# Other steps for the scalar chains, finished rows, Gram products, weight scaling and row loads in a fused feed-forward, attention, feed-forward kernel

## The chip, the cores and the metric

The kernel runs on one core of one Trainium2 chip. The metric is the device time of one execution in microseconds, lower is better. One execution was also recorded by the hardware profiler; its rows are quoted below. Instructions go to five engines with in-order queues of their own: TensorE (PE, with weight loads as PEld), VectorE (DVE), ScalarE (ACT), GpSimd (POOL) and SyncE (SP), which here issues DMAs. They meet only at semaphores.

## The reference

The input is 2 x 2048 rows of 512 numbers. Three blocks follow each other: a feed-forward block, an attention-like block and the same feed-forward block again.

```python
def bitlinear(x, w):                       # rows normalized and quantized, weights ternary
    xn = layer_norm(x)
    x_hat = xn + stop_gradient(absmax_quant(xn) - xn)
    w_hat = w + stop_gradient(ternarize_weights(w) - w)
    return einsum('bsd,od->bso', x_hat, w_hat)

def ffn(x, w_fc, w_proj):                  # 512 -> 2048 -> 512
    return bitlinear(gelu(bitlinear(x, w_fc)), w_proj)

def attn(x, W, b):
    q, k, v = split(x @ W + b, 3)
    qn = q / norm(q, axis=1)               # over the 2048 rows of a batch
    kn = k / norm(k, axis=1)
    return qn * sum(kn * v, axis=1)

x = x + 0.5 * ffn(_layernorm(x), w_fc, w_proj)
x = x + attn(_layernorm(x), W, b)
x = x + 0.5 * ffn(_layernorm(x), w_fc, w_proj)
```

The norms and sums over the rows of a batch need only the Gram matrix of the normalized rows and their column sums, so k and v are never formed. Only q is multiplied out.

## The kernel before

**Tiles and steps.** A tile is 512 rows, in four blocks of 128 (`SUB = 4`). There are 16 tiles (`2 * NT`, n from 0): tiles 0 to 7 are the first feed-forward block over all rows, tiles 8 to 15 the second. Each tile has 16 steps (`STEPS`, s from 0). One step makes a quarter of the hidden layer for one row block, and multiplies an earlier one with the second weight. X holds all rows in SBUF.

**Two matrix products on TensorE.** `fc` (L567) is the first product. From tile 1 on it uses a Strassen scheme: four steps make seven products of 2 x 2 blocks, into the banks H, HY and HG. The sums that it needs are VectorE's: `seed_c12` (L1076, written into HG in the last step of each group of four) and `make_c22` (L1082, in the first step of the next). The first product of a group waits for `c12_seeded`. `proj` (L618) is the second product; it runs 6 steps behind (`LAG`) into the banks A, two row blocks at a time.

**The hidden layer.** ScalarE applies gelu (L857), makes the fp16 high half (L865) and the sum of squares (L872), 3 steps behind (`DELAY`). VectorE makes the low half (`hidden`, L1088), SyncE transposes both by DMA (`turn_g`, L322), and `proj` reads them.

**Scalar chains on GpSimd.** Three kinds of chain of small operations on [128, 2] to [128, 8] tiles turn statistics into a scale and an offset per row: `rows_F` (L407 to L421) for the next feed-forward tile, two row blocks at a time; `rows_A` (the same lines) for the attention block, all four row blocks of a tile at once; and `post` (L442 to L454) for the second product's rows. GpSimd also makes the half rows' sums (`sum_rows`, L468 to L473), halves the Gram blocks (`GD`, L490), and issues the loads of rows (`load_x`, L386) and of weight rows (`load_WT`, `load_row`). All of it stands in one in-order queue, in the order in which `tile` of GpSimd's block writes it.

**Rows on VectorE.** `stats_F` takes the statistics of the next tile's rows (L1005 into st) in steps 6 and 13, `row_F` scales them (L1062) in step 8 and, for the second pair, in step 0 of the next tile, and `low_F` (L1068) makes low halves for the transposes `turn_x`. `attention_rows` takes the finished rows' statistics (L1005 into stA), scales them (`row_A`, L1052) in steps 8 and 10, makes low halves (L1040) in steps 10 and 12, and adds the Gram products (`gram_add`). The second product is finished in two parts per row block: `post_rows` (L1096) adds the mean's part, then `post_product` (L1105) reads the bank A, adds it and signals `x_sub`.

**Attention.** In tiles 1 to 8 TensorE makes four Gram products (`gram`, L635) per tile at the steps `G_AT`. In tiles 5 and 6, and again in 9 and 10, `quad` works out the norms and sums of a batch in steps that count through both tiles (r from 0 to 31). From tile 7 to 14 TensorE multiplies four row blocks by the query weights (`q_product`, L654) at the steps `Q_AT`; VectorE adds each to the rows one step later (`q_add_rows`, L1135 to L1139). The query weights are scaled in two halves, on ScalarE (L977) and VectorE (L1476), at the tile and step pairs of `U_AT`.

**What sets the order.** It is written out by hand: on each engine a loop over tiles and steps, with tables of step numbers as above. Nothing is reordered afterwards.

## Time and profile before

| | us |
|---|---|
| median of 3 runs | 1105.36 |
| lowest, highest | 1104.80, 1106.36 |
| the profiled execution | 1105.39 |
| its span in the trace | 1103.6 |
| TensorE busy in it | 1034.4 (94%) |
| VectorE, ScalarE, GpSimd busy | 748.2, 743.5, 470.4 |

The span is what the trace covers; about 1.8 us of the execution lie around it. Matmul rows of 128 x 512 are listed with some 380 ns each, but overlap: in a row of eight they start closer together than that. An idle stretch is printed in brackets at the end of a timeline row, with the instruction that ended it.

### The profile page before, as it was taken

The page shows a single profiled execution, that of the slowest core. Times are in us where ns is not written, and L with a number is a line of the kernel's source. Part 1 is how long each engine was busy: PE and PEld are TensorE (multiplying, and loading weights), DVE is VectorE, ACT ScalarE, POOL GpSimd, SP SyncE. Part 2 cuts the span into 40 slices and gives each one's busy share as a digit, 9 for nine tenths or more (in the row PEclk, how much of TensorE's full clock was granted, in tenths as well). Part 3 has the DMA queues.
Part 4 walks back from the last instruction along what each step waited for, and adds up shares of the span by engine and source line. Part 5 has one row for each costly group of instructions (what it writes and reads, how often), then busy time and mean ns, then how long its engine had stood idle before and what let it go on. Part 6 is the DMA issues. An engine that isn't in the chain of part 4 may idle for free.

```text
span 1103.6 us, 16706 instructions
## 1 busy us (share of the span) xinstructions
PE 1034.4 (94%) x5204; PEld 483.6 (44%) x5204; DVE 748.2 (68%) x1240; ACT 743.5 (67%) x1634; POOL 470.4 (43%) x1174
## 2 busy tenths in 40 slices
PE   2986899898999799999999999999999999999998
PEld 1432344443444344444454444455444444444443
DVE  7985758767675576778767774775776766655643
ACT  6753758576776555669667585565777768675774
POOL 0246746345364643533634354333434343444411
PEclk9998999999999899999999999999999999999999
DMA  9663675598765575565655747567677676675764
GB/s 342 134 101 76 128 158 110 103 167 133 143 110 98 100 149 107 114 114 102 105 101 91 147 92 144 124 135 134 120 129 142 122 138 116 129 144 108 130 123 105
DMA packets 437000, 139.79 MB, mean 127 GB/s; under 512 B 425904, under 2 KB 425904, under 8 KB 436400
## 3 DMA queue, kind: packets, MB, share of 16 engines
q1 hardware_dynamic: 430848, 123.00, 59.4%
q0 software_dynamic: 4512, 15.73, 5.0%
q8 instruction: 41, 0.67, 0.2%
q14 instruction: 47, 0.39, 0.1%
q10 hardware_dynamic: 1552, 0.01, 0.1%
HBM read 25.17 MB, written 8.39 MB: 30 GB/s over the span
## 4 chain that ended last, share of the span: by engine, by line
PE 61%; DVE 13%; POOL 9%; issue 7%; ACT 5%; DMA 4%; SPq 1%; ACTq 0%; DVEq 0%; POOLq 0%
PE A L618 24%; PE H L567 13%; PE S L654 7%; PE HY L567 6%; PE S L635 3%; PE HG L567 3%; DVE scratch L1088 2%; PE SQ L729 2%; DMA X<-x 2%; PE SQ L635 1%; DMA scratch<-scratch 1%; ACT scratch L872 1%; DVE st L1005 1%; DVE X L1096 1%; DVE scratch L1068 1%
## 5 line engine op out<-in xcount | busy, mean ns | idle before, releaser
L618 PE MATMUL A<-wp,scratch 128*128 128x512 fp8e4 x1984 | 468.2, 379 | 8.9 <-DMA scratch<-scratch 8.1
L618 PEld LDWEIGHTS A<-wp,scratch 128*128 128x128 f16 x1984 | 193.4, 98 | 245.2 <-DMA scratch<-scratch 12.2
L1088 DVE SCALAR_TENSOR_TENSOR scratch<-scratch,kap 128x512 f16<-128x512 f32 x256 | 198.6, 778 | 118.1 <-ACT scratch L865 117.1
L567 PE MATMUL H<-wf,xT 128*128 128x512 fp8e4 x960 | 230.9, 383 | 21.8 <-DVE HG L1076 19.6
L865 ACT ACTIVATE scratch<-scratch,kap 128x512 f16<-128x512 f32 x256 | 184.8, 722 | 8.3
L872 ACT ACTIVATE scratch<-scratch 128x512 fp8e4<-128x512 f32 x256 | 157.4, 615 | 0.0
L567 PEld LDWEIGHTS H<-wf,xT 128*128 128x128 f16 x960 | 92.4, 98 | 136.5 <-DVE HG L1076 26.0
L857 ACT ACTIVATE scratch<-scratch,hscale 128x512 f32<-128x512 f32 x60 | 43.2, 720 | 129.3 <-DVE scratch L1082 129.3
L567 PE MATMUL HY<-wf,xT 128*128 128x512 fp8e4 x480 | 123.7, 380 | 0.0
L407 POOL TENSOR_TENSOR pF<-st 128x2 f32<-128x2 f32 x30 | 16.0, 532 | 209.8 <-DVE st L1005 209.8
L857 ACT ACTIVATE scratch<-H,hscale 128x512 f32<-128x512 f32 x76 | 51.7, 680 | 66.7 <-PE H L567 60.7
L857 ACT ACTIVATE scratch<-HY,hscale 128x512 f32<-128x512 f32 x60 | 41.0, 684 | 73.8 <-PE HY L567 73.8
L654 PE MATMUL S<-U,qT 128*128 128x512 f16 x384 | 88.1, 379 | 0.0
L1082 DVE TENSOR_TENSOR scratch<-H,E 128x512 f32<-128x512 f32 x60 | 41.3, 689 | 47.0 <-PE H L567 46.9
L833 ACT ACTIVATE scratch<-scratch 128x512 f16<-128x512 f32 (+1 forms) x90 | 61.7, 686 | 16.4 <-DVE scratch L1062 13.1
L1068 DVE TENSOR_TENSOR scratch<-scratch 128x512 f16<-128x512 f32 (+1 forms) x90 | 70.7, 785 | 3.0 <-ACT scratch L833 3.0
L567 PEld LDWEIGHTS HY<-wf,xT 128*128 128x128 f16 x480 | 47.2, 98 | 56.3 <-issue 1.7
L442 POOL TENSOR_TENSOR g_half<-g_tot 128x8 f32<-128x8 f32 x32 | 8.1, 253 | 147.6 <-ACT scratch L872 147.5
L468 POOL TENSOR_TENSOR scratch<-scratch 128x256 f32<-128x256 f32 x30 | 24.0, 802 | 94.7 <-DVE scratch L1062 94.6
L1096 DVE SCALAR_TENSOR_TENSOR X<-Tsum,nmc,X 128x512 f32<-128x512 f32 x64 | 45.2, 747 | 28.1 <-POOL nmc L454 27.9
L857 ACT ACTIVATE scratch<-HG,hscale 128x512 f32<-128x512 f32 x60 | 41.0, 683 | 32.6 <-PE HG L567 32.6
L567 PE MATMUL HG<-wf,xT 128*128 128x512 fp8e4 x240 | 61.6, 379 | 0.0
(246 smaller groups left out, 1470.5 us busy)
## 6 DMA issues: line engine op xcount, KB each, us to landing
out<-X SPq DMA_DIRECT2D x32, 256.0 KB, 2.6
X<-x POOLq DMA_DIRECT2D x14, 512.0 KB, 5.1
X<-wfT SPq DMA_DIRECT2D x4, 1024.0 KB, 10.3
scratch<-scratch SPq DMA_TRANSPOSE x256, 3.3
qT<-WT POOLq DMA_DIRECT2D x12, 256.0 KB, 3.6
Gacc<-WT POOLq DMA_DIRECT2D x12, 256.0 KB, 3.4
X<-wpT SPq DMA_DIRECT2D x2, 1024.0 KB, 16.2
scratch<-wpT SPq DMA_DIRECT2D x2, 1024.0 KB, 16.3
```

Source lines behind the costliest of these rows:

```text
L567: last = nc.tensor.matmul(dst[:], xT_block(G // 2, rows, h, c), wf[:, G % 2, block, c, :], start=start and c == 0 and h == 0, stop=False, ...
L618: last = nc.tensor.matmul(A_of(u)[:], GT[:, Q % T_RING, 4 * h + f, :], wp[:, 4 * j + f, :], start=(first and f == 0 and h == 0), stop=(las ...
L635: last = nc.tensor.matmul(g[:, 0:w], hlA[:, l, s, m * P:(m + 1) * P], hlA[:, r, s, m * P:m * P + w], start=(s == 0 and i == 0), stop=(s == ...
L654: last = nc.tensor.matmul(S0[:], qT[:, DC * l + c, s * P:(s + 1) * P], U[:, 0, r, c, :], start=(c == 0 and i == 0), stop=(c == DC - 1 and ...
L833: nc.scalar.activation(hl_part(i, 0), fv[:, at:at + w], ACT.Copy).then_inc(ln_hi["F"], 1)
L857: nc.scalar.activation(gf[:, Q % G_RING, :], src, ACT.Gelu, scale=hscale[:, 0:1], accum_out=g_sum[:, n % 2, i, j:j + 1]).then_inc(gelu_don ...
L865: nc.scalar.activation(GP[:, Q % P_RING, 0:D], gf[:, Q % G_RING, :], ACT.Copy, scale=kap[:, 0:1]).then_inc(hi_done, 1)
L872: nc.scalar.activation(dump, gf[:, Q % G_RING, :], ACT.Square, saturate=False, accum_out=g_sq[:, n % 2, i, j:j + 1]).then_inc(sq_done, 1)
L1068: V.tensor_tensor(hl_part(i, 1), fv[:, at:at + w], hl_part(i, 0), ALU.subtract).then_inc(ln_lo["F"], 1)
L1082: V.tensor_tensor(gf[:, Q % G_RING, :], H[G % 2][:], E5[:], ALU.add).then_inc(c22_made, 1)
L1088: V.scalar_tensor_tensor(g[:, D:2 * D], gf[:, Q % G_RING, :], kap[:, 0:1], g[:, 0:D], ALU.mult, ALU.subtract).then_inc(lo_done, 1)
L1096: V.scalar_tensor_tensor(X[:, row, :], Tsum[:], nmc[:, i:i + 1], X[:, row, :], ALU.mult, ALU.add).then_inc(x_pre, 1)
```

## The change

The work is the same; other steps and another order in the queues are used.

- **Statistics and chains.** `stats_F` moves from steps 6 and 13 to 4 and 10 in tile 0, to 2 and 10 in tiles without query products, to 4 and 12 in the others. `rows_A` becomes two chains of two row blocks; in tiles 2 to 6 the scaling `row_A` moves from steps 8 and 10 to 4 and 9.
- **Finished rows.** `post_product` now comes first and signals `a_read`, for which TensorE's next use of the bank waits; `post_row` follows, at the same step or later, and signals `x_sub`.
- **Gram products** go from steps 13, 14, 15, 15 to 12, 13, 14, 15 in tiles 2 to 6, and to 14, 14, 15, 15 in tile 1. Query products go from steps 2, 5, 8, 11 to 0, 2, 7, 10.
- **Weight scaling** lies wholly in tile 3, with the high and the low half at different steps.
- **Loads.** Both row loads of a tile are issued at the head of GpSimd's tile, two tiles ahead; the four loads of `load_WT` stand there too in tile 1. The halvings `GD` go from the middle to the end of tiles 5 and 9. Two stores per tile move to the next tile.

The core of the diff (the calls in the tile loops follow these tables):

```diff
-        Q_AT = (2, 5, 8, 11)
-        G_AT = (13, 14, 15)
-        U_AT = ((2, 15), (3, 3), (3, 7), (3, 11))
+        Q_AT = (0, 2, 7, 10)
+        Q_ADD = (1, 3, 8, 11)
+        Q_ROW, Q_LOW = (1, 2, 5, 6), (2, 3, 6, 7)
+        U_HIGH, U_LOW, U_TURN = (2, 7, 11, 13), (3, 9, 13, 14), (4, 10, 14, 15)
+        U_TILE = 3
+
+        class Attention:
+
+
+            def __init__(self, n):
+                if n == 1:
+                    self.row, self.high, self.low = (9, 11), (10, 12), (11, 13)
+                    self.gram, self.add = (14, 14, 15, 15), (15, 15, 16, 16)
+                elif n < NT - 1:
+                    self.row, self.high, self.low = (4, 9), (6, 10), (7, 11)
+                    self.gram, self.add = (12, 13, 14, 15), (13, 14, 15, 16)
+                else:
+                    self.row, self.high, self.low = (8, 10), (9, 11), (10, 12)
+                    self.gram, self.add = (13, 14, 15, 15), (14, 15, 16, 16)
...
-                    if n > 0 and s in (2, 3, 4):
-                        turn_x(2 * n - 1, s - 2)
+                    if n > 0 and s in (2, 4, 5):
+                        turn_x(2 * n - 1, (2, 4, 5).index(s))
...
-                    if n >= NT and s == 15:
-                        store(SUB * n)
-                        store(SUB * n + 1)
+                    if n > NT and s in (1, 2):
+                        store(SUB * (n - 1) + s - 1)
...
 
-            def rows_A(k):
-                pool.wait_ge(ln_stat["A"], SUB * (k + 1))
-                scale_and_bias(stA[:], pA[:], 1.0, EPS_LN, XS, False, rA[:, SUB * k:SUB * (k + 1)],
-                               nbA[:, SUB * k:SUB * (k + 1)], rows_A_ready)
+            def rows_A(k, a, b):
+
+                pool.wait_ge(ln_stat["A"], SUB * k + b)
+                scale_and_bias(stA[:, a:b], pA[:, :, a:b], 1.0, EPS_LN, XS, False, rA[:, SUB * k + a:SUB * k + b],
...
             def tile(n, gram, nxt):
+                o, r = quad_of(n, 0)
+                if n < NT - 2:
+                    if n == NT - 4:
+                        pool.wait_ge(u_lo, 8)
+                    load_x(2 * (n + 2))
+                    load_x(2 * (n + 2) + 1)
+                if n == 1:
+                    for c in range(4):
+                        load_WT(c)
                 sum_rows(2 * n - 1)
                 if n == 1:
                     post(0)
-                o, r = quad_of(n, 0)
+                elif gram:
+                    rows_A(n - 1, 0, 2)
...
                 if r == 0:
                     pool.wait_ge(g_lo, DC * (o + 1))
-                    for h in range(2):
-                        for c in range(DC):
-                            last = nc.gpsimd.tensor_scalar(GD[o][:, h, c, :], GH[o][:, h, c, c * P:(c + 1) * P],
-                                                           0.5, None, ALU.mult)
-                    last.then_inc(gd_ready, 1)
...
-                if n < NT - 1:
-                    load_x(2 * (n + 1) + 1)
                 if nxt:
                     rows_F(2 * n + 1)
                 if gram:
-                    rows_A(n - 1)
...
+                    for h in range(2):
+                        for c in range(DC):
+                            last = nc.gpsimd.tensor_scalar(GD[o][:, h, c, :], GH[o][:, h, c, c * P:(c + 1) * P],
+                                                           0.5, None, ALU.mult)
+                    last.then_inc(gd_ready, 1)
...
             pool.wait_ge(tern_p, 2)
             load_x(4)
+            load_x(5)
             rows_F(1)
             sum_rows(0)
+            rows_F(2)
             pool.wait_ge(tern_p, 4)
             nc.gpsimd.memset(hlA[:, 0, :, D:D + 2], 1.0).then_inc(one_set, 1)
             nc.gpsimd.memset(hlA[:, 1, :, D:D + 2], 0.0).then_inc(one_set, 1)
-            rows_F(2)
...
                 if first and n > 0:
-                    pe.wait_ge(x_sub, u - 3 if u < 6 else u - 1)
+                    pe.wait_ge(a_read, u - 3 if u < 6 else u - 1)
...
                     wait(dve, ln_lo["Q"], SUB * (k - (NT - 2) + 2) if k >= NT - 2 else 0)
-                    dve.wait_ge(rows_A_ready, k + 1)
                 else:
                     dve.wait_ge(ln_lo["A"], SUB * k + s - 1)
+                dve.wait_ge(rows_A_ready, SUB * k + (2 if s < 2 else SUB))
...
-            def post_rows(n, pair):
-
-                dve.wait_ge(post_ready, 2 * n + pair + 1)
-                for i in (2 * pair, 2 * pair + 1):
-                    row = SUB * (n % NT) + i
-                    V.scalar_tensor_tensor(X[:, row, :], Tsum[:], nmc[:, i:i + 1], X[:, row, :],
-                                           ALU.mult, ALU.add).then_inc(x_pre, 1)
-
             def post_product(n, i):
+
+                row = SUB * (n % NT) + i
+                dve.wait_ge(post_ready, 2 * n + i // 2 + 1)
+                dve.wait_ge(proj_done, STEPS - SUB + i + 1 if n == 0 else STEPS * n + 8 * (i // 2) + 7 + i % 2)
+                V.scalar_tensor_tensor(X[:, row, :], A_of(SUB * n + i)[:], cP[:, i:i + 1], X[:, row, :],
+                                       ALU.mult, ALU.add).then_inc(a_read, 1)
+
+            def post_row(n, i):
+
+                row = SUB * (n % NT) + i
+                dve.wait_ge(a_read, SUB * n + i + 1)
+                V.scalar_tensor_tensor(X[:, row, :], Tsum[:], nmc[:, i:i + 1], X[:, row, :],
+                                       ALU.mult, ALU.add).then_inc(x_sub, 1)
...
 
                 K = 2 * n
-                if s == 6:
+                if s == (4 if with_q or n == 0 else 2):
                     stats_F(n, 0, with_q)
                 if s == 8:
                     row_F(K)
                 if s in (10, 11, 12):
                     low_F(K, s - 10)
...
-                k = n - 1
-                for i in ({5: (0, 1, 2), 6: (3,)} if n == 1 else {0: (0, 1), 5: (2,), 6: (3,)}).get(s, ()):
+                k, at = n - 1, Attention(n)
+                for i in ({6: (0, 1), 7: (2, 3)} if n == 1 else {1: (0, 1), 6: (2, 3)}).get(s, ()):
                     dve.wait_ge(x_sub, SUB * k + i + 1)
                     ln_stats("A", k, i, SUB * k + i)
-                if s == 8:
-                    row_A(k, 0)
-                    row_A(k, 1)
-                if s == 10:
-                    ln_low("A", k, 0, hlA)
-                    ln_low("A", k, 1, hlA)
-                    row_A(k, 2)
-                    row_A(k, 3)
-                if s == 12:
-                    ln_low("A", k, 2, hlA)
-                    ln_low("A", k, 3, hlA)
-                if s in (14, 15):
-                    gram_add(n, s - 14)
+                if s in at.low:
+                    i = 2 * at.low.index(s)
+                    ln_low("A", k, i, hlA)
+                    ln_low("A", k, i + 1, hlA)
+                if s in at.row:
+                    i = 2 * at.row.index(s)
+                    row_A(k, i)
+                    row_A(k, i + 1)
+                for m in range(DC):
+                    if at.add[m] == s:
+                        gram_add(n, m)
...
+            def finished(n, s):
+
+                if n == 1:
+                    for i in {4: (0,), 5: (1, 2), 6: (3,)}.get(s, ()):
+                        post_product(0, i)
+                    for i in {5: (0,), 6: (1, 2, 3)}.get(s, ()):
+                        post_row(0, i)
+                elif s in (5, 6):
+                    post_product(n - 1, s - 3)
+                    post_row(n - 1, s - 3)
+                if s in (13, 14):
+                    post_product(n, s - 13)
+                if s == 15:
+                    post_row(n, 0)
+                    post_row(n, 1)
 
             def tile(n, with_gram, with_q, nxt, hooks=None, next_q=True):
```

How it moves the instructions. Line numbers of the changed file differ: L1103 there is the gelu low half (L1088 before), L1020 the statistics (L1005), L1077 the scaled rows (L1062), L1067 the attention scaling (L1052), L1091 the seed (L1076), L1097 C22 (L1082), L1083 the low halves (L1068), L1118 and L1111 the row sums and the bank reads (L1096, L1105).

VectorE from step 13 of tile 0 to step 3 of tile 1, before; wf rows are the weight blocks, Tsum a column sum:

```order
L1005 BN_STATS st<-X 128x6 x2
L1088 SCALAR_TENSOR_TENSOR scratch<-scratch,kap 128x512
L1285 TENSOR_TENSOR wf<-wf 128x1024
L1287 TENSOR_TENSOR wf<-wf 128x1024
L1088 SCALAR_TENSOR_TENSOR scratch<-scratch,kap 128x512
L1449 COPY Tsum<-HG 128x512
L1291 TENSOR_TENSOR wf<-wf 128x1024
L1292 TENSOR_TENSOR wf<-wf 128x1024
L1062 TENSOR_SCALAR scratch<-X,rf,nbF 128x512 x2
L1096 SCALAR_TENSOR_TENSOR X<-Tsum,nmc,X 128x512 x2
L1068 TENSOR_TENSOR scratch<-scratch 128x512
L1076 TENSOR_TENSOR HG<-H,E 128x512
```

And now, from the copy of Tsum on:

```order
L1480 COPY Tsum<-HG 128x512
L1077 TENSOR_SCALAR scratch<-X,rf,nbF 128x512 x2
L1317 TENSOR_TENSOR wf<-wf 128x1024
L1318 TENSOR_TENSOR wf<-wf 128x1024
L1083 TENSOR_TENSOR scratch<-scratch 128x512
L1020 BN_STATS st<-X 128x6 x2
L1091 TENSOR_TENSOR HG<-H,E 128x512
L1103 SCALAR_TENSOR_TENSOR scratch<-scratch,kap 128x512
L1097 TENSOR_TENSOR scratch<-H,E 128x512
```

The pair of row sums (L1096) no longer stands ahead of the seed, and the scaled rows stand ahead of the last weight blocks.

VectorE in steps 10 and 11 of tile 0, now; the statistics of the second pair stand here, ahead of a ternary piece (L1403, L1405):

```order
L1103 SCALAR_TENSOR_TENSOR scratch<-scratch,kap 128x512
L1083 TENSOR_TENSOR scratch<-scratch 128x512
L1020 BN_STATS st<-X 128x6 x2
L1103 SCALAR_TENSOR_TENSOR scratch<-scratch,kap 128x512
L1403 TENSOR_SCALAR SB<-scratch,theta 128x2048
L1405 SCALAR_TENSOR_TENSOR wp<-scratch,theta,SB 128x2048
L1083 TENSOR_TENSOR scratch<-scratch 128x512
```

They stood three steps later, behind the weight blocks.

GpSimd in tile 5, before: the end of a `post` chain, the halvings, two weight row loads, one row load, and the next `rows_F`:

```order
L454 TENSOR_TENSOR nmc<-pP,cP 128x2
L490 TENSOR_SCALAR muT<-scratch 128x128 x8
L531 DMA qT<-WT 128x512 x2
L386 DMA X<-x 128x2x512
L407 TENSOR_TENSOR pF<-st 128x2
```

GpSimd at the head of tile 4, now: the end of `rows_F`, both row loads of tile 6, the half rows' sums, and the first chain for two attention blocks:

```order
L439 TENSOR_TENSOR nbF<-pF,rf 128x2
L404 DMA X<-x 128x2x512 x2
L487 TENSOR_TENSOR scratch<-scratch 128x256
L489 TENSOR_TENSOR scratch<-scratch 128x256
L490 TENSOR_TENSOR scratch<-scratch 128x256
L492 TENSOR_TENSOR scratch<-scratch 128x256
L425 TENSOR_TENSOR pA<-stA 128x2
```

The load that stood behind the halvings in tile 5 is now issued a tile ahead.

VectorE in tile 2 around the attention scaling, before (steps 7 to 10):

```order
L1076 TENSOR_TENSOR HG<-H,E 128x512
L1454 TENSOR_REDUCE acol<-X 128x4
L1088 SCALAR_TENSOR_TENSOR scratch<-scratch,kap 128x512
L1082 TENSOR_TENSOR scratch<-H,E 128x512
L1062 TENSOR_SCALAR scratch<-X,rf,nbF 128x512 x2
L1052 TENSOR_SCALAR scratch<-X,rA,nbA 128x512 x2
L1088 SCALAR_TENSOR_TENSOR scratch<-scratch,kap 128x512 x2
L1068 TENSOR_TENSOR scratch<-scratch 128x512
L1040 TENSOR_TENSOR scratch<-scratch 128x512 x2
L1052 TENSOR_SCALAR scratch<-X,rA,nbA 128x512 x2
```

And now (steps 3 to 5):

```order
L1091 TENSOR_TENSOR HG<-H,E 128x512
L1485 TENSOR_REDUCE acol<-X 128x2
L1103 SCALAR_TENSOR_TENSOR scratch<-scratch,kap 128x512
L1097 TENSOR_TENSOR scratch<-H,E 128x512
L1083 TENSOR_TENSOR scratch<-scratch 128x512
L1067 TENSOR_SCALAR scratch<-X,rA,nbA 128x512 x2
L1103 SCALAR_TENSOR_TENSOR scratch<-scratch,kap 128x512
L1111 SCALAR_TENSOR_TENSOR X<-A,cP,X 128x512
L1118 SCALAR_TENSOR_TENSOR X<-Tsum,nmc,X 128x512
```

The scaling of the first two blocks stood behind that of the next tile's rows and now stands four steps ahead of it.

## Rows read from the trace of the kernel before

**Rows 1.** The page: busy us, share, instructions; a group (busy, mean ns).

```profile
PE 1034.4 (94%) x5204; PEld 483.6 (44%) x5204; DVE 748.2 (68%) x1240; ACT 743.5 (67%) x1634; POOL 470.4 (43%) x1174
...
L1088 DVE SCALAR_TENSOR_TENSOR scratch<-scratch,kap 128x512 f16<-128x512 f32 x256 | 198.6, 778 | 118.1 <-ACT scratch L865 117.1
```

**Rows 2.** Waits of TensorE: who for whom, us in total, times, longest.

```profile
PE H L567 <- DVE HG L1076: 19.6, 7, 10.7
PE S L762 <- DVE scratch L1035: 15.7, 1, 15.7
PE A L618 <- DMA scratch<-scratch: 8.1, 7, 2.9
PE S L635 <- issue: 4.6, 5, 1.5
```

**Rows 3.** TensorE in one late stretch: us, busy, granted clock, DMA share, GB/s.

```profile
780.00:845.00 65.00, 64.86 (x310) 1.00 0.74 132
```

**Rows 4.** Timeline of TensorE, tile 1: start, length, instructions, idle before.

```profile
79.11 1.02 PE L567 MATMUL H<-wf,xT 128*128 128x512 fp8e4 x4 [1.21 <-DMA xT<-scratch]
...
100.34 3.60 PE L567 MATMUL H<-wf,xT 128*128 128x512 fp8e4 x8 [10.71 <-DVE HG L1076]
103.72 1.28 PE L567 MATMUL HY<-wf,xT 128*128 128x512 fp8e4 x4
...
109.16 1.89 PE L567 MATMUL H<-wf,xT 128*128 128x512 fp8e4 x8
110.89 1.89 PE L618 MATMUL A<-wp,scratch 128*128 128x512 fp8e4 x8
```

**Rows 5.** Timeline of VectorE, end of tile 0 and start of tile 1.

```profile
77.94 1.28 DVE L1005 BATCH_NORM_STATS2 st<-X 128x6 f32<-128x512 f32 x2
...
88.54 1.00 DVE L1062 TENSOR_SCALAR scratch<-X,rf,nbF 128x512 f32<-128x512 f32 x2 [2.62 <-POOL nbF L421]
97.66 1.42 DVE L1096 SCALAR_TENSOR_TENSOR X<-Tsum,nmc,X 128x512 f32<-128x512 f32 x2 [8.12 <-POOL nmc L454]
...
99.59 0.69 DVE L1076 TENSOR_TENSOR HG<-H,E 128x512 f32<-128x512 f32 x1
```

**Rows 6.** Timeline of GpSimd, the first operation of a chain.

```profile
79.30 1.76 POOL L407 TENSOR_TENSOR pF<-st 128x2 f32<-128x2 f32 x1 [8.53 <-DVE st L1005]
```

**Rows 7.** TensorE in one stretch of the first gap, columns as in rows 3.

```profile
94.00:96.00 2.00, 0.00 (x0) 0.50 0.00 0
```

**Rows 8.** L386, issue (ns min/median/max); L322, transposes issued from 262 to 268.

```profile
L386 POOL DMA_DIRECT2D X<-x x14: 724/815/950, 28.3 to 441.6; - x14
...
DMA to landing us min/median/max: 6.5/7.3/8.1
```

**Rows 9.** Timeline of VectorE, tile 5.

```profile
370.19 1.29 DVE L1005 BATCH_NORM_STATS2 st<-X 128x6 f32<-128x512 f32 x2 [5.83 <-DMA X<-x]
```

**Rows 10.** Timeline of GpSimd, tile 5.

```profile
357.62 5.42 POOL L490 TENSOR_SCALAR muT<-scratch 128x128 f16<-128x128 f16 x8
...
364.17 0.74 POOL L386 DMA_DIRECT2D X<-x  x1
```

**Rows 11.** Timeline of TensorE, gaps in tiles 2 and 5.

```profile
189.84 1.90 PE L618 MATMUL A<-wp,scratch 128*128 128x512 fp8e4 x8 [1.27 <-DMA scratch<-scratch]
...
214.09 0.85 PE L635 MATMUL SQ<-scratch 128*128 128x129 f16 x12 [1.78 <-DVE Gacc L1124]
...
373.39 3.59 PE L567 MATMUL H<-wf,xT 128*128 128x512 fp8e4 x8 [5.96 <-DVE HG L1076]
```

**Rows 12.** Waits of VectorE, columns as in rows 2.

```profile
DVE muT L1135 <- PE S L654: 29.0, 17, 3.0
...
DVE scratch L1052 <- POOL nbA L421: 24.6, 8, 3.1
```

**Rows 13.** Timeline of VectorE, start of tile 7.

```profile
495.74 0.68 DVE L1488 COPY SB<-SQ 128x512 f32<-128x512 f32 x1
```

**Rows 14.** Timeline of TensorE, start of tile 7.

```profile
497.21 1.03 PE L567 MATMUL HG<-wf,xT 128*128 128x512 fp8e4 x4
```

137 lines of the change are left out of this document (61 added, 76 removed).

## The prediction

> **What bounds the kernel now.** Read the busy line of the page first: TensorE is busy 1034.4 of the 1103.6 us span [rows 1]. The kernel is bound by it, the change removes no matmul, and the most that any reordering can give back is the 69.2 us in which TensorE idles. Of these 15.7 are one wait at the very start [rows 2], where the change touches nothing. So the question is what ends the other gaps. The table of waits of TensorE answers it: 19.6 us, in 7 gaps, wait for the seed of block C12 (the sum into HG, L1076 on VectorE), 8.1 us wait for a transposed gelu block (L618), and 4.6 us precede the first Gram product (L635), where the profile names no releaser. The late tiles have next to nothing to give: from 780 to 845 us TensorE is busy 64.86 of 65 [rows 3]. What can be won lies in tiles 1 to 6.
>
> **Start of tile 1: the 10.71 us gap.** TensorE starts tile 1 at 79.11 and stands still before 100.34 [rows 4]. VectorE, which seeds at 99.59, shows why [rows 5]. The statistics of rows 2 and 3 of tile 1 are taken at 77.94, in step 13 of tile 0. GpSimd turns them into scales in a chain of 14 small operations that starts at 79.30 [rows 6] and ends at 88.5, when VectorE's scaled rows start. Behind these stands, in step 2, the pair of row sums (L1096) that waits another 8.12 us for the scales of the finished rows, and behind that the seed of step 3, which needs none of it. In the changed order the statistics are taken in step 10 of tile 0, ahead of a ternary piece and two weight blocks, so the chain runs some 12 us earlier and ends near 76. The row sums move behind the bank reads, to steps 5 and 6. The seed then waits for no scalar chain. I count the gap as gone. Its restart goes too: from 94 us on, with the engine idle since 89.6, the granted clock is 0.50, the lower of its two levels (1.2 GHz) [rows 7], and the first eight matmuls take 3.60 us and the next four 1.28, where the same groups take 1.89 and 1.02 at full clock [rows 4]. That is 1.71 + 0.26 = 1.97 us. Gross gain 10.71 + 1.97 = 12.68.
>
> What takes the place of it. (a) The pair of statistics, 1.28 us [rows 5], now stands ahead of the third piece of the transposed rows, for which tile 1's first product waits: 1.3 us. (b) The chain for rows 0 and 1 of tile 1 starts after one load more (0.8 us each, [rows 8]) and VectorE already waited for that chain in tile 0: 0.8 us. (c) GpSimd now issues six loads of 512 KB in a row near 76 us, just when the last transposes of tile 0 are under way. A gelu transpose lands in about 3.3 us in quiet stretches and took 6.5 to 8.1 beside a single load [rows 8]; this bounds the delay from 0 to 4.9 us. I take 2.5. (d) With 1.3 + 0.8 + 2.5 the idle stretch ahead of tile 1 grows to over 5 us, longer than the 4.4 us after which the clock fell there, so I count one slow restart, 1.97 (bounds 0 and 1.97). (e) In steps 4 to 7 VectorE has four bank reads, four row sums, four statistics, one C22, two low halves and four gelu low halves before the second seed: about 14.4 us at 0.65 to 0.8 us each ([rows 1], L1088, and [rows 5]) against 60 matmuls for TensorE in four steps. Eight matmuls start 110.89 - 109.16 = 1.73 us apart [rows 4], so 60 take 12.96. VectorE starts with some lead; I count 1.0 (0 to 2). Together 1.28 + 0.8 + 2.5 + 1.97 + 1.0 = 7.55 of cost, from 2.1 to 10.95. **Net 5.1 us, from 1.7 to 10.6.**
>
> **Tile 5: the 5.96 us gap.** VectorE waits 5.83 us for a load at 370.19 [rows 9]. It was issued only at 364.17, behind eight halvings (5.42 us) and two other loads on GpSimd's queue [rows 10]. Behind that wait stands the seed, and TensorE resumes at 373.39 with the same slow first group, 3.59 us [rows 11]. Now both loads of a tile are issued a whole tile ahead, and the halvings move to the end of the tile. They are needed by the fifth of the eight term products, in step 3 of the next tile; the last row load before them needs a term of step 14, so 5.4 us of halving end about when tile 6 begins: covered. If the cover failed, the sums of tile 6's first rows would be up to 4 us late. Gross 5.96 + 1.97 = 7.9. VectorE gets the rows' scaling and the diagonal (L1156) into the same step 4, so a new gap of 0 to 1.5 us at the next seed is possible; I take 1.0. **Net 6.9.**
>
> **The attention scales, tiles 1 to 6.** VectorE waits 24.6 us in 8 waits, 3.1 us each, for the attention scales of four row blocks [rows 12], because GpSimd starts that chain only after the one for the next tile's rows. Every gelu low half behind it, and its transpose, comes 3 us late. The gaps of TensorE at 189.84 and like it [rows 11] follow. Their gross worth is the 8.1 and 4.6 us of [rows 2]: 12.7 us. With two chains of two blocks each, the first is ready before step 4 and the second before step 9. The chains add ten operations per tile on GpSimd, which has the time: it is past them before the gelu sums that the next chain needs. But in tiles 7 and 8 the scaling keeps steps 8 and 10, and not every gap has only this cause. I take **10.0, from 5.0 to 12.7.**
>
> **Gram products and weight scaling.** At 214.09 the last Gram product waits 1.78 us for a bank [rows 11]: two products stood in step 15, and VectorE had been held by the weight scaling in the same step. One product per step and the low half one or two steps behind its high half remove that; **1.5, from 0 to 1.8.** The scaling's own instructions are the same ones, moved into tile 3.
>
> **Loads elsewhere.** In four tiles two loads now start together near step 12, beside transposes that have 3 to 6 us of slack there because Gram products lengthen the steps. A load pair costs 0 to 1 us each time: **minus 0.5, from 0 to minus 4.** The Trainium skill, SBUF — State Buffer, section "SBUF: two separate sides", warns of something else: while VectorE holds the port pair that it shares with GpSimd, GpSimd cannot write the descriptors of its DMAs. By that rule the six loads at 76 us, which run beside VectorE's block sums, would be issued late. The trace does not agree so far: its 14 row loads took 0.72 to 0.95 us each to issue [rows 8], whatever VectorE did.
>
> **Tiles 6 to 15.** The query product goes from steps 2, 5, 8, 11 to 0, 2, 7, 10. VectorE waits 29.0 us for such products now [rows 12]; most of it costs nothing, since TensorE is full. In tile 7 the first product needs the copied scale rows; the second copy starts at 495.74 and takes 0.68 [rows 13], and the product could start with the group at 497.21 [rows 14]: 0.8 us of room. Stores, finished rows and statistics move by a step or two. **0, from minus 4 to plus 3.** The tail keeps its order but for one row sum: under 0.3 us.
>
> **Sum.** 5.1 + 6.9 + 10.0 + 1.5 - 0.5 + 0 = 23.0 us off the span: 1103.6 - 23.0 = 1080.6. The profiled execution took 1105.39, 1.8 more than its span, and the median of the runs is 1105.36, the same. So **1082.4 us, rounded to 1082.** All bounds at their best give 10.6 + 7.9 + 12.7 + 1.8 + 3 = 36.0, or 1069; all at their worst 1.7 + 6.4 + 5.0 + 0 - 4 - 4 = 5.1, or 1100.
>
> **Rivals.** *The scales arrive no earlier.* GpSimd's queue is in order, and the second chain stands behind the chains of the finished rows and of the next tile. If it is still late at step 9, VectorE waits as before and the 10.0 shrinks to about 1: 1091. For it: GpSimd's operations stretch next to VectorE's (the 14 that begin in rows 6 take 9 us). Against: the next tile's statistics now come in step 2, so GpSimd never waits for them.
>
> *The burst of loads eats the first gain.* All of (a) to (e) at their upper bounds, and the next transposes late too: the start gives nothing or costs a little, 1105.4 - 18 = 1087. A variant: each of the six issues is held for one instruction of VectorE as long as the statistics of rows 5, 1.3 us. That makes 7.8 us of lateness for the sums of tile 1, of which about 5 would reach TensorE: also near 1087. The page of the Trainium skill named above would have it so; I give that variant 0.04.
>
> *The query products hurt, and the kernel gets slower.* In the eight tiles from 7 to 14 VectorE's three operations on the first query product now stand in step 1, ahead of the seed of step 3; before, they stood behind it. VectorE reaches the seed about 12.2 us into the tile, and TensorE wants it at 12.96 + 2 x 2.6 = 18.2. So the order hurts only if VectorE runs more than 6 us late there. It would then delay each seed by what exceeds 6 us; at 10 us late, 4 us in eight tiles are 32, against 23 won: 1114. Against it: the steps that lengthen VectorE's queue lengthen TensorE's as well, and nothing in rows 3 shows such lateness.
>
> *Nothing happens.* Each removed wait uncovers another at the same place, the low half's gelu for one: 1105.
>
> **How the numbers follow.** My forecast case, 1069 to 1096, gets 0.68. The late scales get 0.12, the burst 0.06 and its port variant 0.04, nothing 0.04, and slower 0.06. A measurement of this kernel tells about 0.2% (2.2 us) from no change. Faster by more than that: 0.68 + 0.12 + 0.06 + 0.04 = 0.90; within it 0.04; slower 0.06. The three faster rivals lie inside the range from 1069 to 1096, which leaves out the two last cases and the far end of the bounds.
>
> **What would show it.** In the profile of the changed kernel: no gap of TensorE over 3 us after tile 1's first product; a gap of 4 to 8 us ahead of that product (near 80 us) if (c) and (d) hold; waits for the attention scales under 5 us in total instead of 24.6; no wait of the statistics for a load after the first tile; TensorE's busy time unchanged at 1034 and its idle time near 46. I am wrong if new gaps stand ahead of seeds in tiles 7 to 14, or if waits for transposes (L618 of before) grow over 10 us.

## The result, and the profile after

The changed kernel takes 1070.64 us (median of 4 runs, 1069.62 to 1071.12) against 1105.08 (1104.58 to 1106.36) before: a ratio of 0.9685, with an interval from 0.9669 to 0.9702. It is 34.4 us faster. The forecast was 1082 with a range from 1069 to 1096, so the time lies in the range, near its lower end. One of the four executions of c2_loads_stats_att below took 1833 us at a granted clock of 0.56; it is left out of that kernel's figures.

The busy line of the page of after, to be held against [rows 1], and then its waits of TensorE, against [rows 2]:

```profile
PE 1030.9 (96%) x5204; PEld 486.7 (46%) x5204; DVE 752.6 (70%) x1242; ACT 742.8 (70%) x1634; POOL 535.7 (50%) x1244
```

```profile
PE SQ L636 <- DMA scratch<-scratch: 4.0, 1, 4.0
PE SQ L755 <- DVE scratch L1220: 2.1, 1, 2.1
...
PE H L585 <- DVE HG L1091: 1.4, 3, 0.5
```

TensorE idles 1068.7 - 1030.9 = 37.8 us instead of 69.2. Waits for seeds fell from 19.6 to 1.4, those for transposes from 8.1 to 4.0, and those of the first Gram product, 4.6, are gone. The rest of the gain is TensorE's busy time, 3.5 us less: fewer groups ran at the lower clock behind a gap.

TensorE's idle time by tile, summed from the brackets of its timeline, shows where (a tile runs from its first product to that of the next; us):

| kernel | tile 1 | tiles 2 to 4 | tiles 5, 6 | tiles 7 to 15 |
|---|---|---|---|---|
| before | 14.9 | 11.3 | 10.2 | 6.0 |
| after | 5.9 | 0 | 3.8 | 0.8 |
| b1_loads | 14.1 | 11.4 | 3.0 | 5.7 |
| b2_loads_stats | 14.8 | 10.0 | 2.3 | 5.3 |
| c2_loads_stats_att | 14.9 | 5.6 | 7.9 | 6.4 |
| d1_and_weights | 14.8 | 3.0 | 6.6 | 7.2 |
| a3_one_chain | 7.2 | 4.0 | 2.3 | 1.4 |
| a4_old_q | 7.3 | 0 | 3.5 | 6.9 |
| c4_one_post | 4.4 | 0 | 3.8 | 0.7 |

In time, from the starts of tiles in both traces: up to the start of tile 2 after gains 155.60 - 147.71 = 7.9 us. Tiles 2 to 4 take 189.1 before and 175.7 after: 13.4. Tiles 5 and 6 take 152.5 before, and 148.0 after, of which 2.6 are a query product that now stands ahead of tile 7's first product: 7.1. The rest gives 6.7. Together 35.1; a slightly longer tail takes 0.2 back.

TensorE in tile 1 of after (start, length, instructions, idle before), the counterpart of [rows 4]:

```profile
80.96 1.02 PE L585 MATMUL H<-wf,xT 128*128 128x512 fp8e4 x4 [1.43 <-DMA xT<-scratch]
...
100.61 2.48 PE L636 MATMUL SQ<-wp,scratch 128*128 128x512 fp8e4 x8 [3.95 <-DMA scratch<-scratch]
102.89 3.02 PE L585 MATMUL H<-wf,xT 128*128 128x512 fp8e4 x8
...
110.73 1.90 PE L585 MATMUL H<-wf,xT 128*128 128x512 fp8e4 x8 [0.50 <-DVE HG L1091]
```

The gap of 10.71 us is gone, but tile 1 starts 1.85 us later, and a new gap of 3.95 us stands at 100.61 with 1.7 us of slower groups behind it. The granted clock was 0.94 from 100 to 102 us and 0.50, the lower level, from 102 to 104, so it fell after TensorE had resumed. What led there, from the timeline of VectorE and then that of GpSimd:

```profile
70.05 2.35 DVE L1405 SCALAR_TENSOR_TENSOR wp<-scratch,theta,SB 128x2048 fp8e4<-128x2048 f32 x1
...
90.54 0.68 DVE L1091 TENSOR_TENSOR HG<-H,E 128x512 f32<-128x512 f32 x1
```

```profile
70.15 2.33 POOL L427 TENSOR_SCALAR pF<-pF 128x2 f32<-128x2 f32 x1
...
81.78 1.18 POOL L439 TENSOR_TENSOR nbF<-pF,rf 128x2 f32<-128x2 f32 x1
...
82.99 1.53 POOL L404 DMA_DIRECT2D X<-x  x2
84.52 2.88 POOL L478 DMA_DIRECT2D X<-WT  x4
```

The chain for the second pair of rows did not end near 76 but at 82.9, since its 14 operations took 0.49 to 2.33 us each beside VectorE's work (L427 took 2.33 us; with VectorE idle, at 54.75, it takes 0.22). The six loads follow at 83. The seed that had come at 99.59 [rows 5] now comes at 90.54. It ends at 91.22, and the product that needs it starts at 91.32, so it is just in time.

The gelu transpose that was issued between the loads, in the view of its line from 84 to 88 us, and then the DMA queues from 78 to 102 us (packets, MB, share of time):

```profile
who waited for it (us, times):
  PE SQ L636: 4.0, 1
...
DMA to landing us min/median/max: 15.8/15.8/15.8
```

```profile
q1 hardware_dynamic: 7114, 1.77, 55.8%
q0 software_dynamic: 864, 3.15, 44.6%
```

It was issued at 84.65 and landed at 100.5, as did the last of the six loads (issued at 86.7, 13.8 us to landing).

### The profile page after: what moved, and what is told of

It reads as the page before. It is cut to its first block, busy times and chain, and to the rows that moved or that the text cites. A ratio compares the mean times of both kernels' runs of the same rounds, so it can differ in the third digit from the quotient of the medians.

```text
span 1068.7 us, 16810 instructions
## 1 busy us (share of the span) xinstructions
PE 1030.9 (96%) x5204; PEld 486.7 (46%) x5204; DVE 752.6 (70%) x1242; ACT 742.8 (70%) x1634; POOL 535.7 (50%) x1244
## 4 chain that ended last, share of the span: by engine, by line
PE 82%; DVE 6%; POOL 5%; ACT 3%; issue 3%; DMA 1%; ACTq 0%; SPq 0%; POOLq 0%; DVEq 0%
PE A L636 35%; PE H L585 18%; PE HY L585 9%; PE S L672 8%; PE HG L585 4%; PE S L653 3%; PE SQ L747 2%; PE SQ L653 1%; DVE scratch L1103 1%; PE SQ L759 1%; PE H L577 1%; DVE wp L1405 1%; DVE SB L1403 1%; ACT scratch L890 1%; PE SQ L755 1%
## 5 line engine op out<-in xcount | busy, mean ns | idle before, releaser
L1103 DVE SCALAR_TENSOR_TENSOR scratch<-scratch,kap 128x512 f16<-128x512 f32 x256 | 196.7, 770 | 133.0 <-ACT scratch L883 132.2
L1083 DVE TENSOR_TENSOR scratch<-scratch 128x512 f16<-128x512 f32 (+1 forms) x90 | 72.6, 806 | 8.2 <-ACT scratch L851 7.7
L1097 DVE TENSOR_TENSOR scratch<-H,E 128x512 f32<-128x512 f32 x60 | 41.3, 689 | 43.3 <-PE H L585 42.1
L851 ACT ACTIVATE scratch<-scratch 128x512 f16<-128x512 f32 (+1 forms) x90 | 61.8, 686 | 14.1 <-DVE scratch L1077 7.6
L672 PEld LDWEIGHTS S<-U,qT 128*128 128x128 f16 x384 | 37.5, 98 | 45.8 <-issue 0.7
L1111 DVE SCALAR_TENSOR_TENSOR X<-A,cP,X 128x512 f32<-128x512 f32 x60 | 44.8, 746 | 12.0 <-POOL nmc L473 6.7
```

The costliest lines, as they stand in the source:

```text
L672: last = nc.tensor.matmul(S0[:], qT[:, DC * l + c, s * P:(s + 1) * P], U[:, 0, r, c, :], start=(c == 0 and i == 0), stop=(c == DC - 1 and ...
L851: nc.scalar.activation(hl_part(i, 0), fv[:, at:at + w], ACT.Copy).then_inc(ln_hi["F"], 1)
L1083: V.tensor_tensor(hl_part(i, 1), fv[:, at:at + w], hl_part(i, 0), ALU.subtract).then_inc(ln_lo["F"], 1)
L1097: V.tensor_tensor(gf[:, Q % G_RING, :], H[G % 2][:], E5[:], ALU.add).then_inc(c22_made, 1)
L1103: V.scalar_tensor_tensor(g[:, D:2 * D], gf[:, Q % G_RING, :], kap[:, 0:1], g[:, 0:D], ALU.mult, ALU.subtract).then_inc(lo_done, 1)
L1111: V.scalar_tensor_tensor(X[:, row, :], A_of(SUB * n + i)[:], cP[:, i:i + 1], X[:, row, :], ALU.mult, ALU.add).then_inc(a_read, 1)
```

## Experiments

All ran beside the kernel before, with medians from 1104.6 to 1106.4 us in these sessions. Intervals are those of the ratio to it. "After" is the changed kernel.

### What makes the gap at 100.61: a1_wt_late and a2_sums_first

a1 is after with this edit (the same pair 2, 3 behind the attention chain):

```diff
-                if n == 1:
-                    for c in range(4):
-                        load_WT(c)
...
                 post(2 * n - 1)
+                if n == 1:
+                    load_WT(0)
+                    load_WT(1)
```

> The changed kernel, with its four loads of weight rows (load_WT) spread over tile 1 again: two after the chain post(1), two after the chain for the attention rows. In the changed kernel TensorE waits 3.95 us at 100.61 for a gelu transpose, and its next two groups run slow (1.7 us more). Theory A, the burst: a transpose that is issued behind a row of loads lands only when they do (issued at 84.65, landed at 100.48, where the last of six loads landed at 100.52). Then, with two loads instead of six there, no transpose of this stretch takes over 7 us, the gap falls under 1.5 us and the slow groups go: 5 us less than the changed kernel, 1065.6. Theory B, ScalarE's queue: ScalarE waits 4.6 us for GpSimd's half row sums, which stand behind the issue of the loads (4.4 us, of which 2.9 go here); by B the gap falls by about 2.9, to 1 us: 1067 to 1068, and it would do so whatever the transposes' landing times are. Theory C, the gap has neither cause: 1070.6, the gap stays at 4.

Measured: 1070.18 (0.9688, 0.9673 to 0.9703), as after. The transposes of the stretch landed in 3.1 to 5.7 us, and the gap at 100.61 was gone, as theory A has it. Theory B is not excluded by this alone. The time did not follow. TensorE, then VectorE, in tile 1 of a1:

```profile
108.77 3.60 PE L588 MATMUL H<-wf,xT 128*128 128x512 fp8e4 x8 [5.25 <-DVE HG L1094]
```

```profile
94.94 0.75 DVE L1114 SCALAR_TENSOR_TENSOR X<-A,cP,X 128x512 f32<-128x512 f32 x1 [2.79 <-POOL nmc L473]
...
100.67 0.75 DVE L1114 SCALAR_TENSOR_TENSOR X<-S,cP,X 128x512 f32<-128x512 f32 x1 [3.05 <-POOL nmc L473]
...
104.19 2.06 DVE L1121 SCALAR_TENSOR_TENSOR X<-Tsum,nmc,X 128x512 f32<-128x512 f32 x3
106.17 1.28 DVE L1023 BATCH_NORM_STATS2 stA<-X 128x6 f32<-128x512 f32 x2
...
108.02 0.69 DVE L1094 TENSOR_TENSOR HG<-H,E 128x512 f32<-128x512 f32 x1
```

The second seed is late on its own account: VectorE waits twice for the scalar chains `post(0)` and `post(1)`, and has row sums and statistics ahead of the seed. In after the transposes' gap hid this.

a2 is after with the half row sums ahead of the loads:

```diff
+                if n == 1:
+                    sum_rows(1)
                 if n < NT - 2:
                     ...
-                sum_rows(2 * n - 1)
+                if n > 1:
+                    sum_rows(2 * n - 1)
```

> The changed kernel, with GpSimd's half row sums (sum_rows(1)) ahead of the six loads at the head of tile 1, which stay together. Theory A, the burst: ScalarE no longer waits 4.6 us, but the six loads still start within 5 us, some 4 us later, and transposes issued among them land when they do, over 10 us after the issue. A gap of 2.5 to 5 us stays, at the same step or one or two later: 1069 to 1072. Theory B, ScalarE's queue behind the issue of the loads: its wait falls under 1 us and the gap goes with it: 1065 to 1066. If both contribute the gap is 1 to 2.5 us: 1067 to 1069.

Measured: 1075.87 (0.9736, 0.9715 to 0.9756), slower than after by 5, which neither theory had. The edit did not free ScalarE as meant: its wait for the half row sums went only from 4.6 to 4.1 us. So the time does not decide between the theories; the landing does. The transpose among the loads was issued at 91.70, behind the two row loads and ahead of the four others, and landed at 110.8, the last load at 110.9. Nothing of ScalarE's queue stands between issue and landing, and a landing after 4 us would have been in time, so the gap is the burst's, and larger than expected. TensorE's timeline, the view of that one transpose, and ScalarE's wait:

```profile
110.90 3.59 PE L639 MATMUL A<-wp,scratch 128*128 128x512 fp8e4 x8 [11.48 <-DMA scratch<-scratch]
```

```profile
DMA to landing us min/median/max: 19.1/19.1/19.1
```

```profile
ACT scratch L854 <- POOL scratch L489: 4.1, 1, 4.1
```

### What the rest of tile 1 lacks: b3_seed_first, b4_both, c4_one_post

b3 is after with three row sums and the statistics of tile 1 behind the seed of step 7:

```diff
-                    for i in {5: (0,), 6: (1, 2, 3)}.get(s, ()):
+                    for i in {5: (0,), 7: (1, 2, 3)}.get(s, ()):
                         post_row(0, i)
...
-                for i in ({6: (0, 1), 7: (2, 3)} if n == 1
+                for i in ({7: (0, 1), 8: (2, 3)} if n == 1
```

> The changed kernel, on VectorE in tile 1 alone: three row sums (post_row) and the attention statistics move from step 6 to 7 and by one step each, behind the seed of step 7. The six loads stay together. With the burst in place the 3.95 us gap at 100.61 comes from transposes and hides the late seed behind it: theory A has no gain, 1070 to 1071, only the gap of 0.50 us at 110.73 goes. If the order on VectorE alone were what tile 1 lacks, 1066.

Measured: 1071.92 (0.9698, 0.9680 to 0.9715). No gain, as expected, but by another path: the gap at the transpose shrank to 2.02 us, and a seed in step 11 then came 3.26 us late (at 123.64).

b4 adds the loads taken apart: `load_x(6)` and `load_x(7)` behind `post(1)`, two loads of weight rows behind `rows_F(3)` and two behind the attention chain.

> b3_seed_first and the loads of tile 1 taken apart: the two row loads behind post(1), two loads of weight rows behind rows_F(3), two behind the attention chain. In a1_wt_late the transposes landed in time and the gap stood in another place: 5.25 us at 108.77 ahead of the second seed, and a slow restart of 1.7, because VectorE's bank reads waited for GpSimd's post chains (ready at 100.6) and three row sums and two statistics (3.3 us) stood ahead of the seed. Theory A: two causes in a row, each hidden by the other. With both removed (1.5 us of load issue ahead of the chains, 3.3 us on VectorE) the gap falls to about 0.5 us and the slow restart goes: 1063 to 1065, below both kernels. Rival B: the next wait follows at once (the attention scales in step 9, or the statistics' rows in step 8), and the time stays at 1069 to 1070.

Measured: 1071.63 (0.9692, 0.9678 to 0.9707). Rival B held: gaps of 2.62 us (seed), 1.33 us (the next rows' transpose) and 0.82 us (seed, behind a wait of 3.69 us for the attention scales) took the place. VectorE's bank reads still waited 3.32 and 3.06 us for GpSimd's chains ahead of them.

c4 shortens that queue. It has b4's loads, the row sums at their place in after, the attention statistics all in step 7, and one chain for the four row blocks of tile 0:

```diff
-                mine = slice(2 * pair, 2 * pair + 2)
+                mine = slice(0, SUB) if n == 0 else slice(2 * pair, 2 * pair + 2)
...
-                tt(nmc[:, mine], m, cP[:, mine], ALU.mult).then_inc(post_ready, 1)
+                tt(nmc[:, mine], m, cP[:, mine], ALU.mult).then_inc(post_ready, 2 if n == 0 else 1)
...
-                post(2 * n - 1)
+                if n > 1:
+                    post(2 * n - 1)
```

> The changed kernel with the loads of tile 1 apart as in b4_both, and one scalar chain for all four row blocks of tile 0 (post(0) and post(1) as one, 14 small operations and 5.8 us less on GpSimd); the attention statistics of tile 1 both in step 7. In b4_both VectorE still waited 3.32 and 3.06 us for the two chains, seeded at 105.65, and the next rows' transposed piece (1.33 us) and the attention scales (3.69 us) followed. Theory A: GpSimd's chains are what bounds tile 1 once the loads are out of the way: VectorE's second wait goes, the seed comes near 103 and the idle time of tile 1 falls from 6.1 to 2 us or less, with no slow restart: 1064 to 1067, below both kernels. Rival B: another wait takes its place again: 1069 to 1071.

Measured: 1066.60 (0.9651, 0.9637 to 0.9666), 4 us below after and the fastest of all; its interval lies below that of after. Its page, TensorE's one gap left in tile 1 behind its start, and the bank read that had waited 3 us, each from its own view:

```profile
PE 1028.1 (97%) x5204; PEld 486.0 (46%) x5204; DVE 751.3 (71%) x1242; ACT 744.1 (70%) x1634; POOL 535.7 (50%) x1229
```

```profile
104.80 1.90 PE L645 MATMUL A<-wp,scratch 128*128 128x512 fp8e4 x8 [2.91 <-DMA scratch<-scratch]
```

```profile
98.55 0.74 DVE L1120 SCALAR_TENSOR_TENSOR X<-S,cP,X 128x512 f32<-128x512 f32 x1
```

The second wait went and no gap of TensorE waits for that seed. The 2.91 us are again a transpose, issued at 98.66 behind two row loads of 96.17 and landed in 6.1 us. So theory A was right in kind, with 4.4 us of idle time left in tile 1 instead of 2.

### What made the gain in tiles 5 and 6, and in 2 to 4: b1, b2, c2, d1, a3

Four kernels add parts to the kernel before, one after the other. b1_loads has the early row loads alone:

```diff
             def tile(n, gram, nxt):
+                if n < NT - 2:
+                    if n == NT - 4:
+                        pool.wait_ge(u_lo, 8)
+                    load_x(2 * (n + 2))
+                    load_x(2 * (n + 2) + 1)
                 sum_rows(2 * n - 1)
```

> The kernel before with one part of the change alone: both row loads of a tile at the head of GpSimd's tile, two tiles ahead, and the sixth load in tile 0 behind the fifth. Everything else stays, the halvings and load_WT too. Theory A, as predicted for tile 5: its gap of 5.96 us goes with its slow restart of 2 us, and other waits for loads with it, but the waits for the attention scales and the gap in tile 1 stay: 7 to 9 us less than before, 1096 to 1098. Rival: the seed in tile 5 is late anyway, through the halvings of 5.4 us ahead of the chains: then the gap only shrinks to 3 us or so and 3 us are won: 1102.

Measured: 1096.00 (0.9908, 0.9891 to 0.9924): 9.5 us. Tile 5 took 6.8 us less, its gap and slow restart gone, tile 6 2.2 us less. Theory A.

b2_loads_stats moves the first pair's statistics:

```diff
-                if s == 6:
+                if s == (6 if with_q or n == 0 else 2):
                     stats_F(n, 0, with_q)
```

> b1_loads and one part more: the statistics of the next tile's first pair in step 2 instead of 6, in tiles 1 to 6. The attention chain is one chain for four row blocks at its old place, the scaled rows in steps 8 and 10. The undoing of the attention part (a3_one_chain) cost only 3.1 us, so most of the waits for attention scales should be won here. Theory A: GpSimd's queue was held by the chain for the next rows, which waited for statistics of step 6; with them in step 2 VectorE's 24.6 us of waits for attention scales fall under 3, and TensorE's transposes' and Gram gaps with them: 9 to 12 us less than b1_loads, about 1086. Rival B: the rest of the change (finished rows' order, weight scaling, Gram steps) is needed for it: under 4 us less than b1_loads.

Measured: 1093.69 (0.9891, 0.9876 to 0.9905), 2.3 us less than b1, though the two intervals overlap. VectorE's waits for the attention scales in b1, then in b2, and the gaps of TensorE that stayed in b2's tile 3 all the same:

```profile
DVE scratch L1052 <- POOL nbA L421: 21.6, 8, 3.1
```

```profile
DVE scratch L1052 <- POOL nbA L421: 9.2, 3, 3.1
```

```profile
254.83 1.90 PE L567 MATMUL H<-wf,xT 128*128 128x512 fp8e4 x8 [1.91 <-DVE HG L1076]
...
264.44 4.44 PE L635 MATMUL S<-scratch 128*128 128x512 f16 x12 [2.54 <-issue]
```

Five of the eight waits went, in tiles 1 to 4 and 6 (tile 5 kept its wait, against what the next expectation says): 12.4 us of VectorE's time. TensorE got 1.4 us of it back in tiles 2 to 4. VectorE did not get free either: its waits for what ScalarE makes (L865, L833, L977) grew by 14.4 us in the same table. Rival B: the wait for the scales, on which the prediction built 10 us, was by itself not what held TensorE.

c2_loads_stats_att adds the two chains, the steps 4 and 9 and the Gram products' steps (the table `Attention` of the diff, in tiles 2 to 6).

> b2_loads_stats and one part more: two chains of two blocks for the attention scales, the scaled rows in steps 4 and 9, and the Gram products in 12, 13, 14, 15, in tiles 2 to 6. From before, loads gave 9.5 us and early statistics 2.3 more, though the waits for attention scales in tiles 2 to 5 went; from the changed kernel, undoing the attention part cost 3.1. TensorE's idle time in tiles 2 to 4 is 10.0 us in b2_loads_stats, 4.0 in a3_one_chain and none in the changed kernel. Theory A: the attention steps and the rest (finished rows' order, weight scaling in one tile) each remove a part of the same lateness of VectorE, so here some 6 to 8 of the 10 us go: 1086 to 1088. Theory B, independent parts: only a3's 3 to 4 us: 1089.5 to 1091. Theory C: nothing without the finished rows' order: 1093 to 1094.

Measured: 1097.20 (0.9928, 0.9908 to 0.9948), 3.5 us slower than b2, which no theory had. Tiles 2 and 4 lost all their idle time (5.1 us), but tile 3 kept 5.6 and tile 6 went from 1.4 to 7.1. In tile 3 VectorE waits for ScalarE's high half of the weights, as it did in b2 (13.5 us). The row of c2's table of waits, and that of before:

```profile
DVE scratch L1490 <- ACT scratch L991: 13.1, 4, 4.6
```

```profile
DVE scratch L1476 <- ACT scratch L977: 11.5, 4, 5.3
```

In tile 6 a term of `quad` waits for a load of weight rows, which GpSimd issues at 415.74, 6.5 us into the tile, behind the new chain for the first two attention blocks. From the timelines of GpSimd, VectorE and TensorE:

```profile
415.29 0.20 POOL L431 TENSOR_TENSOR nbA<-pA,rA 128x2 f32<-128x2 f32 x1
415.74 1.17 POOL L543 DMA_DIRECT2D qT<-WT  x2 [0.25 <-issue]
```

```profile
421.45 0.69 DVE L1209 SCALAR_TENSOR_TENSOR scratch<-SQ,qT 128x512 fp8e4<-128x512 f32 x1 [6.82 <-DMA qT<-WT]
```

```profile
423.88 0.23 PE L750 MATMUL SQ<-muT,U 128*128 128x128 f16 x1 [3.22 <-DVE scratch L1209]
```

d1_and_weights adds the weight scaling at the changed steps:

```diff
-        U_AT = ((2, 15), (3, 3), (3, 7), (3, 11))
+        U_HIGH, U_LOW, U_TURN = (2, 7, 11, 13), (3, 9, 13, 14), (4, 10, 14, 15)
```

> c2_loads_stats_att and one part more: the scaling of the query weights wholly in tile 3 at the changed kernel's steps, the low half on VectorE one or two steps behind its high half on ScalarE (in c2 and before both stood in one step, and VectorE waited 13.1 and 11.5 us in 4 times, up to 5.3). c2 had no idle time of TensorE in tiles 2 and 4, but 5.6 us in tile 3 and 7.1 in tile 6, so it was 3.7 us slower than b2. Theory A: VectorE's wait for the high half is what is left in tile 3; it falls from 13.1 to under 1.5 us, the idle time of tile 3 to under 1: 5 to 6.5 us less than c2, 1091 to 1092.5; tile 6 stays as it is. Theory B: the finished rows (row sums first, each waiting for GpSimd's chain) hold VectorE in tile 3: the wait goes but 3 us or more of TensorE's idle time stay there: 1094.5 to 1096.

Measured: 1091.93 (0.9869, 0.9849 to 0.9889), 5.3 us less than c2, as theory A has it. The wait for the high half is gone from the table of waits; tile 3 takes 6.0 us less and keeps 1.8 us of idle time, at a transpose, where theory A had under 1. Tile 4 gives back 1.5 us, so tiles 2 to 4 gain 4.5. The two profiled executions are only 2.3 us apart, so the size of this step is less certain than its direction.

a3_one_chain comes from the other side: after with the attention part undone (one chain, scaled rows in steps 8 and 10, Gram products in 13, 14, 15, 15).

```diff
-                    self.row, self.high, self.low = (4, 9), (6, 10), (7, 11)
-                    self.gram, self.add = (12, 13, 14, 15), (13, 14, 15, 16)
+                    self.row, self.high, self.low = (8, 10), (9, 11), (10, 12)
+                    self.gram, self.add = (13, 14, 15, 15), (14, 15, 16, 16)
```

> The changed kernel with the attention part undone in tiles 2 to 6: one chain for all four row blocks, at its old place behind rows_F, the scaled rows in steps 8 and 10, the low halves in 10 and 12, the Gram products in 13, 14, 15, 15. The early statistics and loads and the order of the finished rows stay. Theory A, as predicted: the two chains at their steps remove VectorE's waits for the attention scales; without them these waits are back (3 us each, some 15 us in five tiles) and with them the transposes' and Gram products' gaps of TensorE: 10 to 15 us more than the changed kernel, 1081 to 1086. Rival B: the waits went because the statistics of the next tile moved from step 6 to step 2, so that GpSimd reaches the attention chain in time even as one chain; then the waits stay under 1 us each and the time is 1070.6 to 1073 (a bank wait of 1.8 us at the last Gram product may return).

Measured: 1073.71 (0.9717, 0.9699 to 0.9734), only 3.1 us slower. The waits for the attention scales stay at 0.7 us in all: rival B, with a time 0.7 us above its range. What returned is one gap of 1.33 us ahead of a seed in each of tiles 2 to 4, where low halves and scaled rows stand ahead of it:

```profile
185.49 1.90 PE L583 MATMUL H<-wf,xT 128*128 128x512 fp8e4 x8 [1.33 <-DVE HG L1089]
```

Without the first chain at the head of tile 6 its weight rows are issued 1.7 us into the tile instead of 7.9, and after's gap of 2.11 us at 407.60 is gone here. So 3.1 us is a net figure: by the starts of tiles the attention part gives 4.5 us in tiles 2 to 4 and takes 3.1 in tiles 5 and 6.

### Tiles 7 to 14: a4_old_q and c1_old_q_stats

a4 undoes the query steps, and with them the statistics' steps of these tiles:

```diff
-        Q_AT = (0, 2, 7, 10)
-        Q_ADD = (1, 3, 8, 11)
+        Q_AT = (2, 5, 8, 11)
+        Q_ADD = (3, 6, 9, 12)
```

> The changed kernel with the query part undone in tiles 7 to 14: query products at steps 2, 5, 8, 11, added at 3, 6, 9, 12, the query rows scaled at 1, 2, 3, 5 with low halves at 2, 3, 4, 6, and the next tile's statistics at 6 and 13 there. Tiles 7 to 13 gave 6.6 us where the sum had 0. Theory A: these steps made it, since VectorE's three operations for a query product stood next to a seed (gaps of 1.11, 0.45 and 0.30 us ahead of seeds before) and held the finished rows: 4 to 6 us more than the changed kernel, 1075 to 1077. Rival B: the gain in these tiles is the finished rows' order (bank read first), the earlier loads and the split chain, which stay here: 1070.6 to 1072.

Measured: 1077.08 (0.9752, 0.9736 to 0.9768), 6.4 us slower. Tiles 7 to 15 have 6.9 us of idle time, 6.6 of them ahead of seeds. c1 has only the statistics back at steps 6 and 13:

```diff
-                if s == (4 if with_q or n == 0 else 2):
+                if s == (6 if with_q else 4 if n == 0 else 2):
...
-                if s == (12 if with_q else 10):
+                if s == (13 if with_q else 10):
```

> The changed kernel with one half of a4_old_q undone: in tiles 7 to 14 the statistics of the next tile stand in steps 6 and 13 again, while the query products and their additions keep their new steps. a4_old_q cost 6.4 us, with gaps ahead of seeds (2.25 and 1.83 us in tiles 7 and 8, 0.65 in 11 to 13), and VectorE waited 11.4 us in these tiles for the scales of the next tile's rows (none in the changed kernel). Theory A, the scalar chain: the statistics are the cause and the query products have to move only so that the rows are finished in time; then waits for these scales of about 11 us are back, and the time is 1075 to 1077. Theory B, the place of the query products' additions relative to the seeds is the cause: 1070.6 to 1072.

Measured: 1069.87 (0.9680, 0.9666 to 0.9695), the same as after. Theory A falls: the waits for the next rows' scales did not come back either (in after they are 4.0 us, once, in tile 0):

```profile
DVE scratch L1077 <- POOL nbF L439: 4.1, 1, 4.1
```

What is left is the rest of a4's edit: the place of the query products and their additions, theory B, and the steps at which the query rows are scaled (1, 2, 3, 5 in a4, 1, 2, 5, 6 in after), which no run takes apart. That a4 also needs its late statistics is not excluded, since no run has the old query steps with the new statistics. First a4's first tile with such products on VectorE and TensorE, then the same step in after:

```profile
491.12 0.68 DVE L1160 TENSOR_TENSOR muT<-S,SB 128x512 f32<-128x512 f32 x1
...
498.20 0.69 DVE L1091 TENSOR_TENSOR HG<-H,E 128x512 f32<-128x512 f32 x1
```

```profile
498.94 1.25 PE L585 MATMUL H<-wf,xT 128*128 128x512 fp8e4 x5 [2.25 <-DVE HG L1091]
```

```profile
494.14 0.69 DVE L1091 TENSOR_TENSOR HG<-H,E 128x512 f32<-128x512 f32 x1
...
499.80 0.68 DVE L1160 TENSOR_TENSOR muT<-S,SB 128x512 f32<-128x512 f32 x1
```

```profile
495.54 2.75 PE L672 MATMUL S<-U,qT 128*128 128x512 f16 x12
498.12 1.89 PE L585 MATMUL H<-wf,xT 128*128 128x512 fp8e4 x8
```

In a4 (and in before, where TensorE waited 1.11 us at 525.25) the three operations of an addition stand in step 6, ahead of the seed of step 7, and TensorE has done its query product two steps earlier. In after the product of step 7 stands just ahead of the matmuls that need the seed (2.6 us from start to start), and its addition, 2.0 us, behind the seed. The seed gains room on both engines.

## Why the prediction came out as it did

| term | predicted | measured |
|---|---|---|
| start of tile 1 | 5.1 | 4.9 (7.9 to the start of tile 2, less two gaps of tile 1 at 128.66 and 131.48, 2.07 and 0.93 us, that belong to the next term) |
| tile 5 | 6.9 | 7.1 in tiles 5 and 6 |
| attention scales, Gram, weights, loads | 11.0 | 13.4 in tiles 2 to 4 and 3.0 in tile 1: 16.4 |
| tiles 6 to 15 | 0 | 6.7 in tiles 7 to 15 |
| sum | 23.0 | 35.1, less 0.2 in the tail |

**Start of tile 1: right in size, with two places wrong.** The gap of 10.71 us went as argued: ahead of the seed, the scaled rows come 4.3 us earlier and the wait of 8.12 us of the row sums stands elsewhere. No run undoes either of the two, so their shares are read from the trace alone. Costs (a) and (b) came to 1.85 us, 2.1 had been counted, but mostly at other places: 0.66 us ahead of TensorE's group at 60.58 and 0.81 us at a ternary piece (L1405) at 72.45, which the statistics now stand ahead of; at the transposed rows only 0.22. (The eight other kernels with these parts of tile 0 start tile 1 between 79.7 and 81.3 us.) Cost (c) was 3.95 for 2.5 and (d) 1.7 for 1.97, but 20 us later than placed: not ahead of tile 1's first product but at 100.61, since the chain ended at 82.9 and not near 76. The step that failed there is that chain's length: 14.7 us instead of the 9 of [rows 6], since its operations stretched beside VectorE's ternary piece and weight blocks. Cost (e) was 0.5 for 1.0, but only because the transposes' gap hid it: a1 showed it as 5.25 us. Both costs were real, and they do not add up; b4, which treats both, gains nothing, and c4 won 4 us by taking the loads apart and shortening the chains on GpSimd.

**Tile 5: right, with one cost overlooked.** b1 gives the loads 6.8 us there by themselves. The `quad` terms of tile 6 are late by 2.1 us, within the 4 that a failed cover of the halvings was to cost, but by another cause: the first attention chain stands ahead of the weight rows on GpSimd (a3). The prediction counted that queue's operations for the attention scales and not for what stands behind them.

**Attention scales: the size too small, the cause wrong in part.** VectorE's waits fell from 24.6 us to 1.3, as forecast, and the gaps beside them went. The one wait left is in tile 1, where the attention scales are still one chain. But b2 removed most of those waits and TensorE gained 1.4 us. a3 shows that the split is not needed to end them, and that the split and its steps are worth 3.1 us beside the rest. The step that failed is the one from these waits to the gaps of TensorE, the gross 12.7 us: VectorE was late in tiles 2 to 4 for several reasons in one queue, the scales, the place of the scaled rows, and the wait for the weights' high half. The last one stood in the table of waits of before, with 11.5 us in 4 waits, up to 5.3 each, and the prediction gave the weight scaling no more than the 1.78 us Gram gap; d1 measures 5.3 for it by the medians, 4.5 by the starts of tiles 2 to 5. That term of the sum was mis-sized. So was the gross value: 12.7 us left out the slower groups behind some gaps, and the seeds' own gaps in these tiles. How the rest of tiles 2 to 4 divides between the finished rows' order, the later transposes and the other moved steps was not measured one by one: after has no idle time there, d1 has 3.0.

**Tiles 6 to 15: wrong.** The prediction looked at the seed of step 3 alone and found it safe, which it was. The small gaps that were there, 6.0 us in tiles 7 to 15, it took as not to be had. Of these 1.9 us stood ahead of seeds, the others at Gram products, a bank read, a `quad` term and transposes. After keeps 0.8 us of all of them. The query steps are worth 6.4 us by the medians, 5.5 by the starts of tiles 6 and 15, beside the other parts (a4, c1): without them the other parts' gain at the other gaps is lost again at the seeds. What removed each of the other gaps was not taken apart. The rival in which these steps hurt had the sign wrong.

**What the parts give together.** The loads, early statistics, attention and weight parts give 14 us (d1); the whole gives 34. In c2 a part that ended all idle time in two tiles made the kernel slower, since tile 3 stayed late and a new gap came in tile 6. Why tiles 5 and 6 idle 7.9 and 6.6 us in c2 and d1 and only 3.8 in after stays open: all three have the chain ahead of the weight rows.

**Signs named in advance.** No gap over 3 us after tile 1's first product: one of 3.95 came. A gap of 4 to 8 us ahead of that product: 1.43. Waits for attention scales under 5 us: 1.3. No wait of the statistics for a load after the first tile: none. Busy time unchanged and idle time near 46: 1030.9 and 37.8. None of the two signs for being wrong appeared.

## What to carry to other kernels

When an in-order engine feeds the bottleneck, list everything that stands in its queue ahead of each hand-over, with every wait in the table of waits, and treat them as one lateness: removing one wait can give little by itself (b2) and more once the others are gone. Put a piece of independent work of the bottleneck just ahead of the product that needs a hand-over, and the engine's own work for that piece behind the hand-over. Before a row of large loads is issued together, look for small transfers that somebody waits for: here one landed only with the last load.

## What the runs showed of the hardware

**A transpose among loads lands with the last of them.** 15.8 us with six loads of 512 KB (after), 19.1 us with the same six (a2), 4.8 to 6.1 us right behind two (a1, c4), 3.1 us alone. Two more that followed in after, issued at 89.45 and 95.18, took 12.0 and 7.1 us. The number of loads is not all that matters: beside one load in before it was 6.5 to 8.1 us [rows 8], and that bound could not show what six would do. The Trainium skill, DMA: Bandwidth & Descriptors, section "Queues, rings and completion order", says that each DMA engine takes turns between its queues packet by packet. By that rule, if the profile's packets are the page's, it is the number of packets that counts and not the bytes. The trace agrees in kind: from 88 to 96 us, beside the loads, the transposes' queue moved 796 packets with 0.20 MB and the loads 552 with 2.0 MB, while from 73 to 82 us, without loads, the transposes' queue moved 4779. A transpose is some 890 packets and the six loads are 864 in all. The turns are not one for one. What a row of loads costs with fewer packets each was not tried.

**GpSimd's small operations stretch beside some of VectorE's large ones.** The [128, 2] operation of L427 took 2.33 us beside a VectorE operation of 2.35 us (L1405), and 0.22 us with VectorE idle. Beside VectorE's bank reads (L1111, one input in PSUM) the small operations stayed short: 0.21 us at 103.11. The Trainium skill, SBUF — State Buffer, section "SBUF: two separate sides", has GpSimd blocked for the whole of a VectorE instruction that runs in a 2-port mode or has two SBUF inputs, at the port pair that they share; the trace agrees for these operations. For the issue of DMAs, of which the prediction cites a warning, no such hold appeared: VectorE was busy from 83 to 91 us without a break, and the six loads took 0.72 to 0.81 us each to issue. Whether one of VectorE's operations in that stretch ran in a 2-port mode, which the warning speaks of, is not shown.
